# Attention scratch tensors with other strides, fewer stores of the query parts, and bias loads issued by ScalarE

## What was changed

The scratch tensors are laid out as (part, row, head, token), so the eight heads and 512 tokens of one row are 8 KB in one run; before, a run was one head's row of 1 KB. The pairs are regrouped: three copies of query part 0, three of part 1 and two of part 2, each against key parts 0, 1, (2). Each query part is stored once, and the load reads it two or three times by a broadcast. A query side so takes 3 stores and not 5; the keys keep 3. The bias loads that refill the ring (all but the first six) are issued by ScalarE right after its exponentials of tick `U`, and no longer by SyncE at that tick; their wait is the same. The first attention's first half takes one query load per copy, and so has more loads.

```diff
-PARTS_Q = 5
-PARTS_K = 3
-
-STACK = [(0, 2, 0, 0), (2, 3, 1, 0), (5, 3, 2, 0)]
-PAIRS = [((q0 + j) % 3, (k0 + j) % 3) for _, n, q0, k0 in STACK for j in range(n)]
+PARTS = 3
+
+STACK = [(0, 3, 0), (3, 3, 1), (6, 2, 2)]
+PAIRS = [(q, j) for _, n, q in STACK for j in range(n)]
...
-        q_dram = nc.dram_tensor("q_parts", (H, PARTS_Q, DH, S), BF16).ap()
-        k_dram = nc.dram_tensor("k_parts", (H, PARTS_K, DH, S), BF16).ap()
+        q_dram = nc.dram_tensor("q_parts", (PARTS, DH, H, S), BF16).ap()
+        k_dram = nc.dram_tensor("k_parts", (PARTS, DH, H, S), BF16).ap()
...
-            for r, k, q0, k0 in STACK:
-                rows = slice(r * DH, (r + k) * DH)
-                eng.dma_start(qs[rows, hs, cols],
-                              q_dram[hs, q0:q0 + k, :, cols].rearrange("h p d t -> (p d) h t")).then_inc(stack_in[c], 16)
+            for r, n, q in STACK:
+                rows = slice(r * DH, (r + n) * DH)
+                if a + c == 0:
+                    for b in range(r, r + n):
+                        eng.dma_start(qs[b * DH:(b + 1) * DH, hs, cols], q_dram[q, :, hs, cols]).then_inc(stack_in[c], 16)
+                else:
+                    q_part = q_dram[q, :, hs, :].rearrange("d h t -> d (h t)")
+                    eng.dma_start(qs[rows, hs, :], q_part.unsqueeze(0).broadcast_to([n, *q_part.shape])).then_inc(stack_in[c], 16)
                 eng.dma_start(ks[rows, hs, cols],
-                              k_dram[hs, k0:k0 + k, :, cols].rearrange("h p d t -> (p d) h t")).then_inc(stack_in[c], 16)
+                              k_dram[0:n, :, hs, cols].rearrange("p d h t -> (p d) h t")).then_inc(stack_in[c], 16)
...
-                dram, n = (k_dram, PARTS_K) if is_k else (q_dram, PARTS_Q)
-                for j in range(n):
-                    sp.dma_start(dram[hs, j].rearrange("h d t -> h (d t)"),
-                                 parts[i][:, j % 3, :]).then_inc(parts_out[i], 16)
+                dram = k_dram if is_k else q_dram
+                for j in range(PARTS):
+                    sp.dma_start(dram[j, :, hs, :].rearrange("d h t -> h d t"),
+                                 parts[i][:, j, :]).then_inc(parts_out[i], 16)
...
             for U in range(FIRST, LAST + 1):
-                V = U - BIAS_AT
-                if 0 <= V < ALL_UNITS and V % 2 == 1 and V // UNITS in BIASED and bias_pair(V) + BIAS_RING < BIAS_PAIRS:
-                    sp.wait_ge(pt_psum, groups_before(V + 1))
-                    load_bias(sp, bias_pair(V) + BIAS_RING)
                 for step, args in steps.get(U, []):
...
                 if U in GROUP_AT:
                     exponentials(GROUP_AT[U])
+                V = U - BIAS_AT
+                if 0 <= V < ALL_UNITS and V % 2 == 1 and V // UNITS in BIASED and bias_pair(V) + BIAS_RING < BIAS_PAIRS:
+                    act.wait_ge(pt_psum, groups_before(V + 1))
+                    load_bias(act, bias_pair(V) + BIAS_RING)
                 V = U - SPREAD_COPY_AT
```

More of the change, by code:

```diff
@@ L45, with stack_count @@
 NEG = -1e30
-PARTS_Q = 5
-PARTS_K = 3
-STACK = [(0, 2, 0, 0), (2, 3, 1, 0), (5, 3, 2, 0)]
-PAIRS = [((q0 + j) % 3, (k0 + j) % 3) for _, n, q0, k0 in STACK for j in range(n)]
+PARTS = 3
+STACK = [(0, 3, 0), (3, 3, 1), (6, 2, 2)]
+PAIRS = [(q, j) for _, n, q in STACK for j in range(n)]
 EARLY = 2 * P
+def stack_count(c, attentions):
+    first = len(PAIRS) - len(STACK) if c == 0 and attentions else 0
+    return 16 * (2 * len(STACK) * attentions + first)
 ALU = mybir.AluOpType
@@ L702, in stack @@
             a, hs = ATT[s, l], slice(c * HH, (c + 1) * HH)
-            eng.wait_ge(parts_out[2 * c], 16 * PARTS_Q * (a + 1))
-            eng.wait_ge(parts_out[2 * c + 1], 16 * PARTS_K * (a + 1))
+            eng.wait_ge(parts_out[2 * c], 16 * PARTS * (a + 1))
+            eng.wait_ge(parts_out[2 * c + 1], 16 * PARTS * (a + 1))
             if a:
@@ L756, in parts_to_dram @@
                 if a:
-                    sp.wait_ge(stack_in[c], 96 * a)
+                    sp.wait_ge(stack_in[c], stack_count(c, a))
                 sp.wait_ge(lo_done, 4 * a + i + 1)
-                dram, n = (k_dram, PARTS_K) if is_k else (q_dram, PARTS_Q)
-                for j in range(n):
-                    sp.dma_start(dram[hs, j].rearrange("h d t -> h (d t)"),
-                                 parts[i][:, j % 3, :]).then_inc(parts_out[i], 16)
+                dram = k_dram if is_k else q_dram
+                for j in range(PARTS):
+                    sp.dma_start(dram[j, :, hs, :].rearrange("d h t -> h d t"),
+                                 parts[i][:, j, :]).then_inc(parts_out[i], 16)
             def store_part(s, i):
@@ L1104, in hi @@
                 if a:
-                    act.wait_ge(parts_out[i], 16 * (PARTS_K if i % 2 else PARTS_Q) * a)
+                    act.wait_ge(parts_out[i], 16 * PARTS * a)
                 act.activation(parts[i][:, 0, :], dense_bank[QK_BANK[i]][:], ACT.Identity,
@@ L1725, in scores @@
                 if first == 2 * HH or first % UNITS in ((0, BATCH) if a == LAST_ATT else (0, UNITS // 2)) and first:
-                    pe.wait_ge(stack_in[hd // HH], 96 * (a + 1))
+                    pe.wait_ge(stack_in[hd // HH], stack_count(hd // HH, a + 1))
                 if g >= 2:
```

## The program it belongs to

```python
# block 0
Q = (h @ Wq + bq).reshape(B, T, N_HEADS, D_HEAD).transpose(0, 2, 1, 3)
K = (h @ Wk + bk).reshape(B, T, N_HEADS, D_HEAD).transpose(0, 2, 1, 3)
scores = jnp.einsum('bhqd,bhkd->bhqk', Q, K) / np.sqrt(D_HEAD)
scores = jnp.where(causal, scores, -jnp.inf)
attn = jax.nn.softmax(scores, axis=-1)
ctx = jnp.einsum('bhqk,bhkd->bhqd', attn, V)
...
# block 3
scores = jnp.einsum('bhqd,bhkd->bhqk', q / math.sqrt(HEAD_DIM), k)
scores = scores + attention_bias          # (4, 16, 512, 512) float32
scores = jnp.where(src_mask, -jnp.inf, scores.astype(jnp.float32))
probs = jax.nn.softmax(scores, axis=-1).astype(v.dtype)
ctx = jnp.einsum('bhqk,bhkd->bhqd', probs, v)
```

## Where the time went without the edit

| | |
|---|---|
| time, median of 3 runs | 1067.31 us (1066.6 to 1068.29) |
| the profiled execution's own time, its span | 1064.49 us, 1062.7 us |
| mean granted TensorE clock | 0.989 |
| busy: TensorE matmuls, VectorE, ScalarE, GpSimd | 965.9, 660.3, 674.6, 397.7 us |
| bytes moved by SyncE's queue | 147.57 MB in 114196 packets |
| chain that ended last: TensorE, VectorE, issue, ScalarE, GpSimd, DMA, SyncE's queue | 64, 14, 7, 5, 4, 3, 2% |
| bias loads | 128 of 512 KB, 4.6 us from issue to landing |
| stack loads of 384 KB: `qs`, `ks` | 30 and 30, 8.6 and 10.5 us to landing |
| part stores of 128 KB: `q_parts`, `k_parts` | 80 and 48 |

### Profiler output for the unedited kernel

How to read it: one execution, slowest core, us unless ns; L and a number is a source line. 1 busy time by engine, 2 the same in 40 slices (tenths; PEclk the granted TensorE clock), 3 DMA queues, 4 the chain that set the end, 5 groups by cost and what they waited for, 6 DMA issues and landing times.

```text
span 1062.7 us, 21887 instructions
## 1 busy us (share of the span) xinstructions
PE 965.9 (91%) x7753; PEld 670.5 (63%) x7840; DVE 660.3 (62%) x1594; ACT 674.6 (63%) x1554; POOL 397.7 (37%) x651
## 2 busy tenths in 40 slices
PE   8687999898998999989999999998998969999888
PEld 6444657566666576566657576575676645757667
DVE  6687662837837748656863767748548755564651
ACT  4475575774776756757674756758847757475661
POOL 7501040202502951763120341725652057383601
PEclk9899999999999999999999999999999989999999
DMA  6888525134261654945726148685665686734510
GB/s 180 196 223 171 122 81 119 42 76 84 65 160 41 142 181 139 220 164 179 137 70 159 43 130 217 204 188 197 140 239 180 164 251 139 242 124 159 199 42 21
DMA packets 118415, 154.78 MB, mean 146 GB/s; under 512 B 13020, under 2 KB 80988, under 8 KB 118308
## 3 DMA queue, kind: packets, MB, share of 16 engines
q1 hardware_dynamic: 114196, 147.57, 51.6%
q0 software_dynamic: 1968, 3.97, 1.7%
q10 hardware_dynamic: 2144, 1.84, 0.5%
HBM read 134.47 MB, written 18.88 MB: 144 GB/s over the span
## 4 chain that ended last, share of the span: by engine, by line
PE 64%; DVE 14%; issue 7%; ACT 5%; POOL 4%; DMA 3%; SPq 2%; another core or an unknown queue 1%; ACTq 0%; DVEq 0%; POOLq 0%
PE bank L1631 13%; PE bank L1646 13%; PE bank L1760 11%; PE bank L1775 6%; PE bank L1587 4%; PE bank L1736 4%; DVE bias L1435 3%; DVE mrow L1425 3%; PE bank L1617 2%; SPq L761 2%; PE bank L1601 2%; DVE pT L1444 2%; PE bank L1740 2%; PE bank L1551 2%
## 5 line engine op out<-in xcount | busy, mean ns | idle before, releaser
L1066 ACT ACTIVATE bias<-bias,mrow 128x512 f32<-128x512 f32 x256 | 184.1, 719 | 181.5 <-DVE mrow L1435 180.0
L1435 DVE CUSTOM_DVE_ANT_0 bias<-bank,bias 128x512 f32<-128x512 f32 x256 | 175.0, 687 | 196.5 <-PE bank L1736 76.1
L1063 ACT ACTIVATE prob<-bank,mrow 128x128 f32<-128x128 f32 (+3 forms) x256 | 133.4, 526 | 146.4 <-DVE mrow L1425 145.1
L1026 POOL TENSOR_TENSOR bias<-bias,negmask 128x256 f32<-128x256 f32 x280 | 183.2, 685 | 95.3 <-DMA bias<-in_fside_Bx16xSxS 92.1
L1760 PE MATMUL bank<-ident,bias 128*128 128x128 f32 x1024 | 156.5, 276 | 29.3 <-ACT pT L1075 21.6
L1760 PEld LDWEIGHTS bank<-ident,bias 128*128 128x128 f32 x1024 | 124.2, 142 | 89.7 <-ACT bias L1066 35.5
L1425 DVE TENSOR_REDUCE mrow<-bank 128x1 f32<-128x512 f32 (+3 forms) x176 | 111.3, 636 | 96.5 <-PE bank L1743 95.8
L1631 PE MATMUL bank<-hT,w 128*128 128x512 f32 x352 | 165.0, 599 | 0.0
L1646 PE MATMUL bank<-w,gT 128*128 128x256 f32 x704 | 159.3, 381 | 0.0
L993 POOL TENSOR_TENSOR norm_rows_t<-norm_rows_t,minus_half 128x4 f32<-128x4 f32 x23 | 23.9, 1037 | 346.6 <-DVE norm_rows_t L1289 346.5
L1444 DVE COPY pT<-bank 128x512 f32<-128x512 f32 (+1 forms) x216 | 143.5, 664 | 10.7 <-PE bank L1760 10.3
(11 more groups left out here) (181 smaller groups left out, 1201.3 us busy)
## 6 DMA issues: line engine op xcount, KB each, us to landing
bias<-in_fside_Bx16xSxS SPq DMA_DIRECT2D x128, 512.0 KB, 4.6
w<-in_L_cond_W SPq DMA_DIRECT2D x16, 1024.0 KB, 5.4
qs<-q_parts SPq DMA_DIRECT2D x30, 384.0 KB, 8.6
ks<-k_parts SPq DMA_DIRECT2D x30, 384.0 KB, 10.5
q_parts<-parts SPq DMA_DIRECT2D x80, 128.0 KB
k_parts<-parts SPq DMA_DIRECT2D x48, 128.0 KB
w<-in_L_cond_Wi SPq DMA_DIRECT2D x4, 1024.0 KB, 5.1
w<-in_L_cond_Wo SPq DMA_DIRECT2D x4, 1024.0 KB, 5.5
```

The lines of the kernel that those rows point to most:

```text
L1026: pool.tensor_tensor(b_n, b_n, negmask[:, t, keys], ALU.add).then_inc(masked, 1)
L1063: act.activation(prob_of(U), score_bank[g % 2][:, i * n:(i + 1) * n], ACT.Exp, bias=mrow[:, U % ROW_RING:U % ROW_RING + 1], accum_out=rsum ...
L1066: act.activation(prob_of(U), prob_of(U), ACT.Exp, scale=-1.0, bias=mrow[:, U % ROW_RING:U % ROW_RING + 1], accum_out=rsum[:, U % ROW_RING: ...
L1435: v.tensor_tensor_reduce(out=prob_of(U), in0=score_bank[g % 2][:], in1=prob_of(U), scale=-1.0, scalar=3e38, op0=ALU.add, op1=ALU.min, accu ...
```

## Measured

Change in run time: +3.2%.

| | before | after |
|---|---|---|
| median | 1067.8 us (1066.6 to 1072.63, 4 runs) | 1101.88 us (1095.23 to 1104.23, 4 runs) |
| ratio | | 1.0316, 95% interval 1.0273 to 1.036 |
| profiled execution, span | 1064.49, 1062.7 us | 1099.85, 1098.0 us |
| mean granted TensorE clock | 0.989 | 0.970 |

A forecast was written before the change was run, and what follows sets the result against it. The prediction took TensorE to set the pace except where the bias runs dry behind stores and stack loads in SyncE's queue. It summed 1067.3 - 17 (9 and 8 us regained) + 5 for later exponentials to 1055 us, range 1044 to 1069.

The forecast's parts named there:

- What bounds the kernel: TensorE sets the pace, busy 134.33 of 140 us from 530 to 670, except where the bias runs dry, 845 to 875.
- The stack loads in longer runs lighten the load: Stack loads ahead of the bias come in longer runs and two of eight stores go; part of the 17 us gain.
- The bias in a queue of its own comes back in time: Stack loads and stores no longer hold up the bias, so dry stretches run like their neighbours; part of the 17 us gain.
- that stretch: 845 to 875 us, TensorE busy 19.93 of 30; at its neighbours' 96% the work takes about 21 us, returning 9.
- the other pauses: A second dry stretch near 440 to 454 and shorter pauses near 474, 480, 709 and 989; 8 us gained for all.
- The cost on ScalarE: 122 bias issues move to ScalarE at 0.9 us each, at most 110 us into idle time; later exponentials cost 5 us.
- The strongest way to slower: ScalarE issues stand for descriptor space, each delaying an exponential by 0.2 us net; gain 8, cost 21, 1080 us; slower overall 0.14.

## Review

### Why the prediction was wrong

The prediction was 1055 us against 1067.3 us before, faster with a chance of 0.76; measured were 1101.88 us. The main cause of the loss: the new query loads read one part two or three times by a broadcast whose slowest dimension is 3 or 2, and such a load runs on only that many of the 16 DMA engines. With the query parts loaded once per copy, in 16 rows each and all else as changed, the kernel took 1060.06 us, 41.8 us less than the changed kernel. With the bias loads issued by SyncE again, so without the second queue, the same edit was worth 50.2 us (1112.44 to 1062.25). With these loads per copy and a padded key tensor that gave the key loads a slowest dimension of 3 or 2 and no broadcast, it took 1110.74 us.

How it reached the end of the program: a bias load has landed only when its last packet has. Of the 1024 packets of four bias loads issued behind one stack of query and key loads, 822 had ended by 647.2 us and only 922 by 655.7 us, while 0.19 of the DMA was busy from 648 to 656. The first of the four landed 21.9 us after its issue, VectorE stood 12.30 us for it, and TensorE stood with it and came back at a mean granted clock of 0.64. The longest bias landing of the program was 25.8 us, behind another stack. The Trainium skill, "DMA: Bandwidth & Descriptors", in "Why a DMA increments its semaphore by 16 and not by 1", says the number of engines is the largest up to 16 that divides the slowest dimensions of both sides; the three engines busy in the trace and the run with padded keys agree.

Point by point:

- *What bounds the kernel.* Right in kind: where bias tiles are at hand TensorE sets the pace, and the kernel loses time where the bias runs dry. The change made more such stretches, not fewer: GpSimd's wait for bias rose from 92.1 to 154.0 us.
- *The stack loads in longer runs lighten the load.* This is the step that failed. The prediction counted bytes, runs and stores, put the cost of the new loads at nothing and so took them as spread over all engines; it did not ask what the slowest dimension of the new access pattern is. With the layout alone (bias still on SyncE) the kernel took 1112.44 us, 45.4 us more than the 1067.0 us of the kernel before. Where the loads are spread, the long runs and the two stores less gave 4.75 us with the bias on SyncE (1062.25 us), and nothing on top of the second queue (1060.06 us with both, 1057.35 us with the queue alone).
- *The bias in a queue of its own comes back in time.* Right in direction by itself: with only the queue changed the kernel took 1057.35 us, 9.65 us less than before, and VectorE's stand of 5.98 us near 858 went. The terms were sized otherwise: 9 us were forecast for that stretch and it gave 4.1, as TensorE was busy 82 to 84% of it and not the 96% of its neighbours; 8 us were forecast for the other pauses and they gave 5.8, of which 5.3 lie between 431 and 496 us. But a queue of its own is not engines of its own. In the changed kernel the queue still helps, by 10.6 us (1112.44 to 1101.88).
- *The cost on ScalarE.* Too high per issue: 0.9 us each was read from four issues on SyncE right behind six stack loads; on ScalarE they took 0.37 us, 122 of them 46 us, and TensorE's waits for ScalarE rose by about 1 us in the run with the queue alone, where 5 us had been allowed.
- *The strongest way to slower.* It was that ScalarE's issues stand as SyncE's did and delay the exponentials, with 1080 us. That did not happen: the longest of the 122 issues took 0.41 us in the changed kernel. What made it slower, a load that uses few engines, was not among the rivals. (The sum there was loose as well: 0.2 us for each of 122 issues is 24 us, not 21.)

### What to carry to other kernels

When a DMA gets a new access pattern, look at its slowest dimension before its bytes and its run length: 3 copies outermost put a load of 384 KB on 3 engines, and bias loads paid for it whether they were in the same queue or in another. In a trace, a long wait for a DMA while the DMA share is near 3/16 points to this fault and not to a lack of bandwidth. Of a change in several parts, time the parts: here one gained 9.65 us alone and another lost 45. The lowest median of these runs (1057.35 us) belongs to the second queue with the old layout.

### What the runs showed of the hardware

- The loss is in the pattern as the load carries it, not in the copies: one row of padding behind each key part in a DRAM tensor, never read, cost about 50 us (1060.06 to 1110.74 us, the kernel before beside them at 1067.0 and 1065.46 us), when 3 parts of 16 rows could no longer be written as 48 equal steps.
- Issue time is no fixed price: a bias load took SyncE 0.37 us to issue in the median and up to 8.4 us in the changed kernel with the bias put back on SyncE, in one order with the loads that hold few engines. From ScalarE, in a queue without those loads, it took 0.37 us in the median and 0.41 us at most in the changed kernel. In the changed kernel three key stores behind such loads took 17.13 us to issue.
- The granted clock of TensorE fell to 0.72 and 0.64 in the two windows at and after the 10 us without a matmul; in the kernel with one query load per copy, where TensorE kept on after the same stack, it stayed at 1.00.
